# A mixture-of-experts stage that works on each expert's own token list, in place of all tokens through all experts

## The chip, the cores and the metric

The kernel runs on one core of a Trainium2 chip. Its time is the device time of one execution, in microseconds. Three runs of the kernel before gave 4616.42, 4617.96 and 4627.95 us (median 4617.96). One further execution was recorded by the hardware profiler, and the rows shown come from it.

## The reference

The input `x` is 16 sequences of 256 tokens with 128 channels (4096 tokens), with a context of 1601 rows per sequence. Four residual blocks follow each other:

```python
x = x + cross_and_causal_attention(layernorm(x), ctx)      # part a, 16 heads of 8
x = x + dense_moe(layernorm(x))                            # part b, 8 experts, gated
x = x + cross_attention(layernorm(x), ctx)                 # part c
x = x + block_forward(layernorm(x))                        # parts d and e
```

`block_forward` is causal self-attention with rotary embedding (part d), and then the mixture of experts that is part e:

```python
capacity = ceil(2.0 * N / E)                               # N = 4096, E = 8: 1024
gates = softmax(flat @ Wgate); _, top_inds = top_k(gates, 2)
pos = cumsum(mask, axis=0) * mask - 1                      # place of a token in its expert's list
keep = (pos < capacity) & mask
hmid = gelu(exp_in @ W1[e] + b1[e]); exp_out = hmid @ W2[e] + b2[e]   # 128 -> 512 -> 128
moe[token] += exp_out[e, place] * gate                     # only for kept pairs
```

So each token goes to its two best experts, each expert takes at most 1024 tokens in token order, and a pair that comes too late is dropped.

## The kernel before

Token `n` lies on partition `n % 128`; there are 32 tiles of 128 tokens (`TILES`). Each engine has its own program, and semaphores order them. Between phases all five engines meet (`phase_end`, L191: a drain, a signal and a wait for five signals). The DMAs are issued by SyncE (SP in the profile) on one queue.

The parts run one after the other: a, b, c, d, e. A part with attention has a phase of layernorm and projections (`proj_*`), for a and c one that builds keys and values of the context (`ctx_*`), and one of attention (`attn_*`). Parts b and e have projections, gates (`gates_*`) and experts (`ffn_*`).

**Attention (a, c, d).** A unit of work is a quad q: four heads of one sequence, 64 quads in all. TensorE makes scores with queries on the partitions (units "S"), VectorE takes their row maxima (L873, L877), GpSimd splits each maximum into three bf16 parts (`m_parts`, L1006 to L1017), TensorE transposes them (event "Mb", L813), and VectorE copies them into `mrow` (L906). In parts a and c, SyncE then loads `mrow` beside the queries (`m_load`, L1050 to L1058). TensorE makes the scores again, transposed (units "T", `t_half` L730), ScalarE takes the exponential (L849) into a ring of four slots `p_ring`, and TensorE multiplies by the values (`pv_unit`, L776). A fixed order of these events, the same list for all engines, is written by `attn_plan` (L604): in every quad the two units on the causal diagonal come last, and the value product of a unit is issued two units after its scores. The causal mask enters as matmuls: L713 to L716 add `mask_qk` to the scores of the maxima, and in `t_half` two matmuls per half unit (L747 to L749) add `mask_kq` to the transposed scores, 16 a quad in parts a and d.

SyncE loads the queries and keys of the quad four ahead (`quad_loads`, L1033) as soon as the scores of the present quad are done.

**Part e.** After layernorm and logits, `gates_dve` (L1108) runs a chain of small VectorE instructions on 128 x 256 values (32 tiles times 8 experts), each waiting for the one before: softmax, the two best experts, the running count of each expert (two matmuls, L1174 and L1175, and a doubling sum over tiles), and a gate that is zero for an expert that does not take the token. TensorE and VectorE then add the second bias times the gates to `x` (L1177 to L1188, L1153 to L1160). After that `ffn_*` runs 8 experts; for each, 8 chunks of 512 tokens, and for each chunk four slices k of the hidden layer:

- `up` (L1243): three fp32r matmuls (high and low parts of weights and tokens) of 512 columns into one bank,
- ScalarE's Gelu over 512 columns (L1297),
- `down` (L1232): four fp32 matmuls of 128 tokens each, recorded as eight instructions,
- after the fourth slice, four VectorE instructions that add the result times the gate to `x` (L1338).

All 4096 tokens go through all 8 experts; the gate makes most of the products zero. At the end SyncE stores `x` (L1474).

## Time and profile before

| what | value |
|---|---|
| runs | 4616.42, 4617.96, 4627.95 us |
| the profiled execution: its own time / its span in the trace | 4622.37 / 4620.7 us |
| busy: TensorE, VectorE, ScalarE, GpSimd | 87%, 71%, 61%, 7% of the span |
| part a, d, e in the span | about 500 to 1700, 3690 to 4124, 4124 to 4620.7 us |
| TensorE clock granted over the span | 0.949 of full speed |

The span is what the trace covers; the execution's own time is 1.7 us longer. Busy shares are means over stages with different limits, so a stage is read from its own stretch of the trace.

### The profile page before, as it was taken

To read this page: it belongs to the slowest core of one execution; us is meant where nothing else is said; L and a number is where in the kernel's file an instruction comes from. 1 tells how busy PE (TensorE), PEld (TensorE's weight loads), DVE (VectorE), ACT (ScalarE), POOL (GpSimd) and SP (SyncE) were. 2 spreads that over 40 slices of the span, in tenths; PEclk is the share of its full clock that TensorE was granted. 3 is DMA by queue.
4 is the path that set the end of the run, shared out by engine and by line. 5 is a ranking of instruction groups with operands and counts; after the bars stand their busy time and mean duration, and the time that the engine had idled before them with its cause. 6 is when DMAs were issued, how large, how long until landed. Compare 5 with 4: busy or idle time off the path is not lost. (4 is left out here: it accounts for less than half of the span.)

```text
span 4620.7 us, 106572 instructions
## 1 busy us (share of the span) xinstructions
PE 4034.0 (87%) x42180; PEld 2366.1 (51%) x42180; DVE 3270.6 (71%) x5044; ACT 2812.0 (61%) x5320; POOL 325.3 (7%) x1217
## 2 busy tenths in 40 slices
PE   3769999999999979999955999999999659978999
PEld 1524444444444458888833333333333236657998
DVE  7468888888888845555555899999999675563222
ACT  3547777777777743333344788888888624433554
POOL 3000000000000000000000000000000001110000
PEclk9879999999999979999977999999999879988999
DMA  5853333323333210000069223232332131120000
GB/s 163 272 140 55 58 55 58 53 53 62 51 54 59 41 56 1 0 0 0 3 184 243 46 53 58 49 58 52 54 59 46 42 122 42 42 77 1 0 0 19
DMA packets 276094, 286.75 MB, mean 62 GB/s; under 512 B 31236, under 2 KB 216280, under 8 KB 274776
## 3 DMA queue, kind: packets, MB, share of 16 engines
q1 hardware_dynamic: 275672, 280.86, 27.0%
q8 instruction: 297, 4.87, 0.5%
q14 instruction: 125, 1.02, 0.1%
HBM read 172.05 MB, written 107.52 MB: 61 GB/s over the span
## 5 line engine op out<-in xcount | busy, mean ns | idle before, releaser
L849 ACT ACTIVATE arenaA<-psum 128x512 f32<-128x512 f32 (+2 forms) x3840 | 2028.1, 582 | 690.4 <-PE psum L755 460.3
L873 DVE TENSOR_REDUCE mp<-psum 128x2 f32<-128x802 f32 x2048 | 1975.9, 991 | 258.4 <-PE psum L704 219.0
L704 PE MATMUL psum<-kst,arenaA 48*128 48x401 bf16 x4096 | 1041.8, 343 | 133.3 <-DVE mp L873 74.9
L793 PE MATMUL psum<-arenaA,arenaB 128*32 128x256 f32 x13312 | 1065.5, 391 | 59.9 <-ACT osb L857 59.8
L755 PE MATMUL psum<-arenaA,kst 51*128 51x256 bf16 (+1 forms) x6656 | 1053.8, 274 | 2.3 <-ACT arenaA L849 2.3
L755 PEld LDWEIGHTS psum<-arenaA,kst 51*128 51x128 bf16 (+1 forms) x6656 | 397.9, 96 | 633.2 <-ACT arenaA L849 562.1
L1238 PEld LDWEIGHTS psum<-arenaA,arenaB 128*128 128x128 f32 x4096 | 535.3, 191 | 45.3 <-ACT arenaB L1297 1.6
L1238 PE MATMUL psum<-arenaA,arenaB 128*128 (+1 forms) x4096 | 539.1, 274 | 0.9 <-ACT arenaB L1297 0.8
L704 PEld LDWEIGHTS psum<-kst,arenaA 48*128 48x128 bf16 x4096 | 322.9, 94 | 315.8 <-DVE mp L873 221.1
L793 PEld LDWEIGHTS psum<-arenaA,arenaB 128*32 128x32 f32 x13312 | 265.7, 108 | 397.3 <-ACT arenaA L849 219.0
L1292 ACT ACTIVATE arenaB<-psum,stat 128x512 f32<-128x512 f32 x256 | 175.9, 687 | 358.8 <-PE psum L1247 358.8
L1363 DVE SCALAR_TENSOR_TENSOR arenaB<-psum,stat,arenaB 128x512 f32<-128x512 f32 x256 | 191.6, 749 | 281.2 <-ACT arenaB L1292 272.0
L1245 PE MATMUL psum<-xl,wh 128*128 128x512 f32 x768 | 347.0, 452 | 6.6 <-DVE xl L1323 6.6
L877 DVE TENSOR_REDUCE mps<-psum 128x6 f32<-128x768 f32 x256 | 239.5, 956 | 106.7 <-PE psum L715 106.4
L1247 PE MATMUL psum<-xh,wh 128*128 128x512 f32 x768 | 303.8, 396 | 0.0
L1246 PE MATMUL psum<-xh,wl 128*128 128x512 f32 x768 | 301.2, 392 | 0.0
L1297 ACT ACTIVATE arenaB<-psum,stat 128x512 f32<-128x512 f32 x256 | 175.8, 687 | 189.8 <-PE psum L1247 189.1
L1323 DVE TENSOR_TENSOR xl<-xnT,xh 128x512 fp32r<-128x512 f32 x128 | 87.9, 687 | 255.9 <-ACT xh L1276 255.9
L748 PE MATMUL psum<-mask_kq,sel 64*128 64x128 bf16 x2048 | 232.4, 216 | 0.0
L745 PE MATMUL psum<-arenaA,kss 51*128 51x256 bf16 (+3 forms) x1024 | 222.4, 249 | 0.1
L715 PE MATMUL psum<-mask_qk,sel 64*128 64x128 bf16 x2048 | 211.6, 219 | 0.0
L474 PE MATMUL psum<-arenaB,wkv 128*128 128x401 f32 (+1 forms) x256 | 109.1, 575 | 95.7 <-DVE arenaB L516 53.9
(166 smaller groups left out, 4145.7 us busy)
## 6 DMA issues: line engine op xcount, KB each, us to landing
kx_d<-arenaB SPq DMA_DIRECT2D x96, 400.2 KB
kst<-kx_d SPq DMA_DIRECT2D x256, 150.1 KB
kst<-kx_d SPq DMA_DIRECT2D x256, 100.1 KB
vx_d<-arenaB SPq DMA_DIRECT2D x32, 768.0 KB
arenaB<-vx_d SPq DMA_DIRECT2D x32, 768.0 KB
arenaB<-in_ctxT SPq DMA_DIRECT2D x32, 400.2 KB, 5.3
kst<-kx_d SPq DMA_DIRECT2D x256, 50.0 KB
qs_d<-arenaB SPq DMA_DIRECT2D x48, 256.0 KB, 3.5
```

What stands on the lines that cost most here:

```text
L704: return pe.matmul(psum[:, bank, 0:SC], qst[rows, g, hp, qt * P:(qt + 1) * P], kst[rows, g, hp, k0:k0 + SC], start=True, stop=True)
L745: pe.matmul(ps[:, hp, :], kss[rows, g, hp, own * P:(own + 1) * P], qss[rows, g, hp, own * P:T], start=(hp == 0), stop=False, skip_group_ch ...
L748: last = pe.matmul(ps[:, hp, 0:P], sel64[half64, h, :], mask_kq[half64, h, :], start=False, stop=bool(c.cross) and hp == 1 and h == 1, ski ...
L755: last = pe.matmul(ps[:, hp, :], kst[rows, g, hp, t * P:t * P + m], qst[rows, g, hp, :], start=True, stop=True)
L793: last = pe.matmul(psum[32 * j:32 * j + VC, 6, 0:T], vq[0:m, g % 2, t, j, :], pr[0:m, je, :], start=(t == 0), stop=(t == KT - 1), skip_gro ...
L849: act.activation(p_ring[0:m, grp % 4, 2 * e:2 * e + 2, 0:n], psum[0:m, t_bank(c, q, u, e), 0:2 * n].rearrange("p (j q) -> p j q", j=2), AC ...
L873: dve.tensor_reduce(mp[:, par, qt, hp:hp + 3:2, quarter], psum[:, bk:bk + 2, 0:SC], AX.X, ALU.max, negate=True).then_inc(s.s_free, 1)
L877: dve.tensor_reduce(mps[:, par, :, hp:hp + 3:2].rearrange("p a e -> p e a"), psum[:, bk:bk + 2, 0:3 * P].rearrange("p e (a n) -> p e a n", ...
L1238: last = pe.matmul(psum[:, 4 + ch % 2, t * C:(t + 1) * C], f_h[q % 4][:, t * P:(t + 1) * P], w_out[:, one(e), k, :].rearrange("p e c -> p ...
L1245: pe.matmul(psum[:, bank, :], wh[:, k, m, :], xl[:, r, :], start=True, stop=False)
L1246: pe.matmul(psum[:, bank, :], wl[:, k, m, :], xh[:, r, :], start=False, stop=False)
L1247: pe.matmul(psum[:, bank, :], wh[:, k, m, :], xh[:, r, :], start=False, stop=True).then_inc(done, 1)
```

## The change

In part e the loop over all tokens and all experts is replaced. `moe_gates_dve` computes, after the same softmax, choice and count, the slot `e * 1024 + place` of each of a token's two pairs. `moe_dispatch` has GpSimd scatter the token rows (128 channels, the token's number, the key of its second expert and two gates: 132 words) into a list `xe_d` in DRAM with 64 indirect DMAs of 128 rows. Then 32 tiles of 256 slots (four per expert) are loaded, turned, put through the same two layers, scaled by the gate, and scattered by GpSimd with another 64 indirect DMAs into `ye_d` in DRAM, two rows per token. When all have landed, SyncE loads `ye_d` (4 MB) in four pieces, VectorE adds both rows of each token to `x`, and `x` is stored in four pieces. The lists are filled beforehand by two DMAs on SyncE's queue in part c (quads 8 and 16): an unused slot holds a row number out of range, and `ye_d` holds zeros.

In parts a and d the mask matmuls of `t_half` go: GpSimd sets the entries above the diagonal to zero after the exponential (`mask`), and the value product of a diagonal unit waits for that (`p_masked`).

The rows of part e's layernorm are 132 words apart (`xn_of`), the second bias comes spread over all partitions (512 KB in place of 4 KB), and some small tiles are set up by GpSimd at the start. The diff, cut to its core:

```diff
-                    pe.matmul(ps[:, hp, :], kss[rows, g, hp, own * P:(own + 1) * P], qss[rows, g, hp, own * P:T],
-                              start=(hp == 0), stop=False, skip_group_check=True)
-                    for h in range(2):
-                        last = pe.matmul(ps[:, hp, 0:P], sel64[half64, h, :], mask_kq[half64, h, :], start=False,
-                                         stop=bool(c.cross) and hp == 1 and h == 1, skip_group_check=True)
+                    last = pe.matmul(ps[:, hp, :], kss[rows, g, hp, own * P:(own + 1) * P], qss[rows, g, hp, own * P:T],
+                                     start=(hp == 0), stop=bool(c.cross) and hp == 1, skip_group_check=True)
                     if not c.cross:
                         last = pe.matmul(ps[:, hp, :], pick[half64, hp, e, :], mrow[half64, g % 2, own * P:T],
                                          start=False, stop=(hp == 1), skip_group_check=True)
...
+                own, t, m, n = seg(c, u)
+                if own is None:
+                    pe.wait_ge(s.p_ready, q * c.NT + 2 * u + 2)
+                else:
+                    pe.wait_ge(s.p_masked, 2 * q + own + 1)
...
+            def mask(q, own):
+                pool.wait_ge(s.p_ready, q * c.NT + 2 * (KT * c.cross + own) + 2)
+                diagonal = p_ring[:, (q * c.NG + KT * c.cross + own) % 4, :, 0:P]
+                pool.affine_select(out=diagonal, in_=diagonal, compare_op=ALU.is_ge, fill=0.0, base=0,
+                                   pattern=[[0, 4], [1, P]], channel_multiplier=-1).then_inc(s.p_masked, 1)
...
+            for q in range(NQ4):
+                if q + 1 < NQ4:
+                    m_parts(q + 1)
+                if c.self_ and not c.cross:
+                    mask(q, 0)
+                if q + 1 < NQ4:
+                    if q:
+                        pool.wait_ge(s.pv_done, q * c.NG)
+                    copies(q + 1)
+                if c.self_:
+                    if c.cross:
+                        mask(q, 0)
+                    mask(q, 1)
...
                 quad_loads(b + 1, g)
+                if c.name == "c" and q == 8:
+                    sp.dma_start(xe_d.rearrange("(p n) w -> p n w", p=P),
+                                 fill[:, :].unsqueeze(1).to_broadcast([P, E * CAP // P, RW])).then_inc(filled, 16)
+                if c.name == "c" and q == 16:
+                    sp.dma_start(ye_d.rearrange("(p n) c -> p n c", p=P),
+                                 fill[:, 0:C].unsqueeze(1).to_broadcast([P, 2 * TOK // P, C])).then_inc(filled, 16)
...
+            link(tt(r_c, psum[:, 0, 0:256].rearrange("p (t e) -> p t e", e=E), src, ALU.add))
+            link(dve.tensor_scalar(r_a, r_c, float(CAP), FAR, ALU.is_gt, ALU.mult))
+            link(dve.scalar_tensor_tensor(r_c, rank[:, :, :], -float(CAP), r_c, ALU.mult, ALU.add))
+            link(tt(r_c, r_c, r_a, ALU.add))
+            for one, place, j in ((r_1, r_p1, 0), (r_2, r_p2, 1)):
+                link(tt(r_b, one, r_c, ALU.mult))
+                link(dve.tensor_reduce(place, r_b, AX.X, ALU.add))
+                dve.tensor_scalar(slot_of[:, j, :], place, float(E * CAP - 1), None, ALU.add).then_inc(s.placed, 1)
+            link(tt(r_1, r_1, L, ALU.mult))
+            link(dve.tensor_reduce(r_g1, r_1, AX.X, ALU.add))
+            dve.tensor_copy(xr[:, :, C + 2], r_g1).then_inc(s.placed, 1)
+            link(tt(r_2, r_2, L, ALU.mult))
+            link(dve.tensor_reduce(r_g2, r_2, AX.X, ALU.add))
+            dve.tensor_tensor(xr[:, :, C + 3], r_g2, r_g1, ALU.subtract).then_inc(s.placed, 1)
...
+            pool.wait_ge(s.placed, PLACED)
+            pool.wait_ge(filled, 32)
+            for t in range(TILES):
+                for j in range(2):
+                    pool.indirect_dma_start(xe_d, bass.IndirectOffsetOnAxis(slot_of[:, j, t:t + 1], 0), xr[:, t, :], None,
+                                            bounds_check=E * CAP - 1, oob_is_err=False).then_inc(s.sent, 16)
...
+            sp.wait_ge(s.sent, 16 * 2 * TILES)
+            for t in range(MT):
+                r = t % 4
+                if t >= 4:
+                    sp.wait_ge(s.turned, t - 3)
+                    sp.wait_ge(s.row, t - 3)
+                sp.dma_start(xt[:, r], xe_d[256 * t:256 * (t + 1)].rearrange("(h p) w -> p h w", p=P)).then_inc(s.loaded[r], 16)
+            for r in range(4):
+                sp.wait_ge(s.scattered[r], 32 * (MT // 4))
+            rows = ye_d.rearrange("(t p j) c -> p t j c", p=P, j=2)
+            for i in range(4):
+                sp.dma_start(yl[:, 8 * i:8 * i + 8], rows[:, 8 * i:8 * i + 8]).then_inc(s.yl[i], 16)
+            for i in range(4):
+                sp.wait_ge(s.added, 2 * i + 2)
+                sp.dma_start(out_dram[:, 8 * i:8 * i + 8, :], x3[:, 8 * i:8 * i + 8, :]).then_inc(loaded, 16)
+                count["in"] += 16
+            sp.wait_ge(loaded, count["in"])
...
+            def up(t, k):
+                q, e, r = FC * t + k, t // 4, t % 2
...
+                to = psum[:, q % 2, 0:256]
+                pe.matmul(to, wh[:, k, e % 2, :], xl[:, r, 0:256], start=True, stop=False)
+                pe.matmul(to, wl[:, k, e % 2, :], xh[:, r, 0:256], start=False, stop=False)
+                pe.matmul(to, wh[:, k, e % 2, :], xh[:, r, 0:256], start=False, stop=True).then_inc(s.g, 1)
...
+            def down(t, k):
+                q, e = FC * t + k, t // 4
+                pe.wait_ge(s.h, q + 1)
+                if k == 0 and t >= 2:
+                    pe.wait_ge(s.sum, t - 1)
+                for h in range(2):
+                    last = pe.matmul(psum[:, 4 + t % 2, h * C:(h + 1) * C], m_h[q % 4][:, h * P:(h + 1) * P], w_out[:, e, k, :],
+                                     start=(k == 0 and h == 0), stop=(k == FC - 1), skip_group_check=True)
+                last.then_inc(s.o, 1)
...
+            for t in range(MT):
+                for k in range(FC):
+                    up(t, k)
+                    if k == 1 and t + 1 < MT:
+                        turn(t + 1)
+                    if k:
+                        down(t, k - 1)
+                    elif t:
+                        down(t - 1, FC - 1)
+            down(MT - 1, FC - 1)
...
+            def scale(t):
+                r = t % 4
+                act.wait_ge(s.sum, t + 1)
+                act.wait_ge(s.row, t + 1)
+                if t >= 4:
+                    act.wait_ge(s.scattered[r], 32 * (t // 4))
+                for h in range(2):
+                    act.activation(yo[:, r, h, :], fo[:, t % 2, h, :], ACT.Copy, scale=gain[:, r, h:h + 1]).then_inc(s.y, 1)
...
+            for t in range(MT):
+                e = t // 4
+                for k in range(FC):
+                    q = FC * t + k
+                    act.wait_ge(s.g, q + 1)
+                    if q >= 4:
+                        act.wait_ge(s.o, q - 3)
+                    act.activation(m_h[q % 4], psum[:, q % 2, 0:256], ACT.Gelu, bias=b1s[:, 0, e, k:k + 1]).then_inc(s.h, 1)
+                    if t % 4 == 1 and e + 1 < E:
+                        w_high(e + 1, k)
+                    if k == 1 and t:
+                        scale(t - 1)
+                    if k == 2 and t + 1 < MT:
+                        x_high(t + 1)
+            scale(MT - 1)
...
+            def x_low(t):
+                dve.wait_ge(s.turned, t + 1)
+                if t >= 2:
+                    dve.wait_ge(s.xlo, t - 1)
+                    dve.wait_ge(s.g, FC * (t - 1))
+                dve.tensor_scalar(xa[t % 2], psum[:, 6 + t % 2, 0:256], colv[:, 2:3], colv[:, 3:4], ALU.mult, ALU.add)\
+                   .then_inc(s.xa, 1)
+                dve.wait_ge(s.xhi, t + 1)
+                dve.tensor_tensor(xl[:, t % 2, 0:256], xa[t % 2], xh[:, t % 2, 0:256], ALU.subtract).then_inc(s.xlo, 1)
...
+            def slots(t):
+                r, key = t % 4, float(E - t // 4)
+                dve.wait_ge(s.loaded[r], 16 * (t // 4 + 1))
...
+                dve.scalar_tensor_tensor(gain[:, r, :], second, key, xt[:, r, :, C + 3], ALU.is_equal, ALU.mult)\
+                   .then_inc(s.gain, 1)
+                dve.scalar_tensor_tensor(row_of[:, r, :], second, key, xt[:, r, :, C], ALU.is_equal, ALU.add)\
+                   .then_inc(s.gain, 1)
+                dve.wait_ge(s.gain, 2 * t + 2)
+                dve.tensor_tensor(gain[:, r, :], gain[:, r, :], xt[:, r, :, C + 2], ALU.add).then_inc(s.row, 1)
...
+            def total(t):
+                dve.wait_ge(s.o, FC * (t + 1))
+                if t >= 2:
+                    dve.wait_ge(s.y, 2 * (t - 1))
+                dve.tensor_tensor(fo[:, t % 2], psum[:, 4 + t % 2, 0:256].rearrange("p (h c) -> p h c", h=2),
+                                  b2f[:, t // 4, :].unsqueeze(1).to_broadcast([P, 2, C]), ALU.add).then_inc(s.sum, 1)
+            for k in range(FC):
+                w_low(0, k)
+            x_low(0)
+            for t in range(MT):
+                if t:
+                    total(t - 1)
+                slots(t)
+                if t % 4 == 2 and t // 4 + 1 < E:
+                    for k in range(FC):
+                        w_low(t // 4 + 1, k)
+                if t + 1 < MT:
+                    x_low(t + 1)
+            total(MT - 1)
+            for i in range(4):
+                ts = slice(8 * i, 8 * i + 8)
+                dve.wait_ge(s.yl[i], 16)
+                for j in range(2):
+                    if j:
+                        dve.wait_ge(s.added, 2 * i + 1)
+                    dve.tensor_tensor(x3[:, ts, :], x3[:, ts, :], yl[:, ts, j, :], ALU.add).then_inc(s.added, 1)
...
+        def moe_pool(pool, c):
+            s = c.mo
+            for t in range(MT):
+                r = t % 4
+                pool.wait_ge(s.row, t + 1)
+                pool.wait_ge(s.y, 2 * t + 2)
+                for h in range(2):
+                    pool.indirect_dma_start(ye_d, bass.IndirectOffsetOnAxis(row_of[:, r, h:h + 1], 0), yo[:, r, h, :], None,
+                                            bounds_check=2 * TOK - 1, oob_is_err=False).then_inc(s.scattered[r], 16)
```

## Rows read from the trace of the kernel before

**Rows 1.** Stretches of part e: length, busy by engine (count), granted clock, DMA share, GB/s.
```profile
4124.00:4166.00 42.00, 20.70 (x96) 20.17 (x96) 29.05 (x33) 12.27 (x17) 8.82 (x1) 0.52 0.40 151
4166.00:4199.00 33.00, 16.77 (x100) 13.56 (x100) 22.78 (x49) 1.70 (x2) 0.00 (x0) 0.60 0.00 1
4199.00:4612.00 413.00, 408.12 (x2816) 373.77 (x2816) 121.32 (x369) 217.77 (x361) 0.00 (x0) 0.99 0.00 0
```

**Rows 2.** Groups by shape, 4060 to 4622: count, busy us, mean ns, idle before and releaser.
```profile
L1297 ACT ACTIVATE arenaB<-psum,stat 128x512 f32<-128x512 f32 x256 | 175.8, 687 | 189.8 <-PE psum L1247 189.1 <-ACT stat L1284 0.7
...
L1276 ACT ACTIVATE xh<-xnT 128x512 fp32r<-128x512 f32 x64 | 39.8, 622 | 0.0
...
L1279 ACT ACTIVATE wh<-arenaA 128x128 fp32r x24 | 7.2, 299 | 0.0
```

**Rows 3.** One slice of the expert loop: start us, length us, instruction.
```profile
4604.29 0.47 PE L1245 MATMUL psum<-xl,wh 128*128 128x512 f32 x1
...
4604.60 0.39 PE L1246 MATMUL psum<-xh,wl 128*128 128x512 f32 x1
...
4605.07 1.05 PE L1238 MATMUL psum<-arenaA,arenaB 128*128 128x128 f32 x8
...
4605.88 0.47 PE L1245 MATMUL psum<-xl,wh 128*128 128x512 f32 x1
```

**Rows 4.** VectorE in the gates of part e: start us, length us.
```profile
4166.03 0.42 DVE L1118 TENSOR_REDUCE arenaB<-osb 128x32 f32<-128x256 f32 x1
...
4175.59 0.43 DVE L1134 TENSOR_TENSOR osb<-osb,arenaB 128x256 f32<-128x256 f32 x1
...
4183.11 0.43 DVE L1150 TENSOR_TENSOR osb<-osb,arenaB 128x256 f32<-128x256 f32 x1
```

**Rows 5.** GpSimd's groups over the whole span: count, busy us, mean ns, idle before.
```profile
L985 POOL COPY arenaB<-arenaB 128x384 f32<-128x384 f32 x128 | 64.3, 503 | 215.5 <-DMA arenaB<-vx_d 185.9 <-PE psum L793 29.5
L990 POOL COPY arenaB<-arenaA 128x64 f32<-128x64 f32 x128 | 30.0, 234 | 26.2 <-PE psum L790 26.2
...
L1491 POOL TENSOR_SCALAR_AFFINE_SELECT ident<-ident 128x128 f32<-128x128 f32 x1 | 0.3, 292 | 0.2 <-POOL ident L1490 0.2
```

**Rows 6.** What SyncE waited for, 4100 to the end: total us, times, longest.
```profile
SPq L82 <- DMA out_x<-x: 8.3, 1, 8.3
```

**Rows 7.** DMA issues by tile: count, size, median us from issue to landing.
```profile
arenaA<-qs_d SPq DMA_DIRECT2D x256, 48.0 KB, 1.9
```

**Rows 8.** GpSimd and VectorE side by side in part e's layernorm.
```profile
4142.10 8.82 POOL L1529 TENSOR_TENSOR x<-x,arenaB 128x4096 f32<-128x4096 f32 x1 [28.24 <-DVE arenaB L224]
...
4143.67 8.34 DVE L231 TENSOR_TENSOR arenaB<-arenaB,stat 128x1024 f32<-128x1024 f32 x1
...
4153.94 1.23 DVE L231 TENSOR_TENSOR arenaB<-arenaB,stat 128x1024 f32<-128x1024 f32 x1
```

**Rows 9.** Part a: GpSimd at two quads, VectorE on the diagonal, with idle time before.
```profile
1007.09 0.20 POOL L1011 CAST mpt<-mx 128x16 bf16<-128x16 f32 x1 [20.30 <-DVE mx L894]
...
1027.73 0.20 POOL L1011 CAST mpt<-mx 128x16 bf16<-128x16 f32 x1 [18.82 <-DVE mx L894]
...
1023.30 0.99 DVE L873 TENSOR_REDUCE mp<-psum 128x2 f32<-128x802 f32 x1 [0.51 <-PE psum L704]
1024.71 1.82 DVE L877 TENSOR_REDUCE mps<-psum 128x6 f32<-128x768 f32 x2 [0.42 <-PE psum L715]
```

**Rows 10.** Part d: TensorE's transpose of the maxima in two quads following each other.
```profile
3880.46 0.27 PE L813 MATMUL psum<-ident,mpt_own 128*128 128x128 bf16 x2 [0.45 <-POOL mpt_own L1017]
...
3885.58 0.27 PE L813 MATMUL psum<-ident,mpt_own 128*128 128x128 bf16 x2 [0.45 <-POOL mpt_own L1017]
```

**Rows 11.** Part c: SyncE's DMA issues, start us and length us.
```profile
3408.35 0.32 SPq L1042 DMA_DIRECT2D arenaA<-qx_d  x1
3414.30 1.46 SPq L1057 DMA_DIRECT2D arenaA<-mrow  x2
...
3425.29 0.31 SPq L1042 DMA_DIRECT2D arenaA<-qx_d  x1
```

More of the change, by code:

```diff
@@ L68 @@
 CAP = 1024
+RW = C + 4
+FAR = 1.0e6
 EPS = 1e-5
@@ L174, in build @@
         res_d = scratch("res_d", [P, TILES, C], F32)
+        xe_d = scratch("xe_d", [E * CAP, RW], F32)
+        ye_d = scratch("ye_d", [2 * TOK, C], F32)
+        fill, twice = sb("fill", [P, RW]), sb("twice", [P, TILES])
+        filled = sem("filled")
         res = arenaB[:, 8192:12288]
@@ new lines, in build, with moe_sems @@
+        b2f = kflat[:, 0:2 * E * C].bitcast(F32).rearrange("p (e c) -> p e c", e=E)
+        def moe_sems(n):
+            class r:
+                dve, act, pe = sem(n + "_mg_dve"), sem(n + "_mg_act"), sem(n + "_mg_pe")
+                placed, sent = sem(n + "_mo_placed"), sem(n + "_mo_sent")
+                loaded = [sem(f"{n}_mo_loaded{i}") for i in range(4)]
+                scattered = [sem(f"{n}_mo_scattered{i}") for i in range(4)]
+                turned, xa, xhi, xlo = (sem(n + "_mo_" + k) for k in ("turned", "xa", "xhi", "xlo"))
+                whi, wlo = sem(n + "_mo_whi"), sem(n + "_mo_wlo")
+                g, h, o = sem(n + "_mo_g"), sem(n + "_mo_h"), sem(n + "_mo_o")
+                gain, row, sum, y = (sem(n + "_mo_" + k) for k in ("gain", "row", "sum", "y"))
+                yl = [sem(f"{n}_mo_yl{i}") for i in range(4)]
+                added = sem(n + "_mo_added")
+            return r
@@ new lines, in build, with moe_gates_act, moe_gates_pe @@
+        PLACED = 5
+        FOUND = 5 + 6 + 5 + 1
+        def moe_gates_act(act, c):
+            act.wait_ge(c.mo.dve, 2)
+            act.activation(r_b, r_a, ACT.Exp).then_inc(c.mo.act, 1)
+        def moe_gates_pe(pe, c):
+            s = c.mo
+            pe.wait_ge(s.dve, FOUND)
+            m = r_m.rearrange("p t e -> p (t e)")
+            pe.matmul(psum[:, 0, 0:256], upper[:, :], m, start=True, stop=True).then_inc(s.pe, 1)
+            pe.matmul(psum[:, 1, 0:256], ones[:, :], m, start=True, stop=True).then_inc(s.pe, 1)
```

169 lines of the change are left out of this document (145 added, 24 removed).

## The prediction

> **What bounds the kernel now.** I read the stretches of part e first, then the groups by shape in it, the timeline of one slice, and last the waits on the diagonal of parts a and d. The expert loop is 413 us long and TensorE is busy in 408 of them at a granted clock of 0.99, the 2.4 GHz level [rows 1]: it is TensorE's stage, and VectorE (121 us) and ScalarE (218 us) wait in it. One slice takes 4605.88 - 4604.29 = 1.59 us, and 8 experts x 8 chunks x 4 slices x 1.59 = 407 [rows 3]. Ahead of the loop lie 42 us of layernorm and logits and 33 us of gates, in which TensorE is half busy at a clock of 0.52 to 0.60, so partly at the 1.2 GHz level [rows 1]. Part e with the store takes 4620.7 - 4124 = 497 us. In part a a quad takes 1027.73 - 1007.09 = 20.6 us, and on the diagonal VectorE waits 0.51 and 0.42 us for TensorE [rows 9]. In part d a quad takes 5.12 us, and once in it TensorE waits 0.45 us for GpSimd [rows 10].
>
> **Part e, step by step.** Layernorm and logits stay: 42 us. Rows 132 words apart change no instruction's count, and the 0.5 MB of second bias is loaded while they run.
>
> Gates. The chain runs from 4166.03 to 4183.54, 17.5 us, with links of 256 elements every 0.46 us (0.43 and a handoff) [rows 4]. It loses the product with the mask (0.46), the capacity test and the last product (0.33 and 0.46), and gains a short copy (0.2), then ten links of 256 elements, one scalar operation (0.33) and four short ones (0.2): 17.5 - 1.25 + 0.2 + 4.6 + 0.33 + 0.8 = 22.2. The transposes and second-bias matmuls that fill the rest of the 33 us go.
>
> Dispatch. 64 indirect DMAs follow each other on GpSimd with nothing beside them, since the first tile may be loaded only when all have landed. No row shows an indirect DMA. From below, 128 rows at the rate of the last store (4096 rows of 512 B in 8.3 us) are 0.26 us [rows 6], about GpSimd's price for one small instruction (0.23 to 0.29) [rows 5]. From above, the dearest DMA issue shown is 0.73 us, for which the issuer writes no row addresses itself [rows 11]; I allow four times that, 2.9, since here a program on GpSimd reads 128 indices and writes a source and a destination for each. I take 1.3, nearer to the issue row than to the end: 64 x 1.3 = 83, plus 1.9 for the last to land [rows 7], 85 us. The ends are 19 and 188.
>
> The Trainium skill has a price that no row shows: "DMA: Bandwidth & Descriptors", section "Anatomy of one DMA — SWDGE (gpsimd) path", gives about 2.0 us fixed for a GpSimd DMA plus bytes over 436 GB/s. As an estimate by that page, 64 blocks of rows in series would be 64 x 2.15 = 138 us and the time 55 us longer than forecast; the page speaks of one DMA to its end, and these don't wait for each other.
>
> Start of the loop: load 1.9 [rows 7], transpose, affine step, high and low parts, first slice, some of it at 1.2 GHz: 5 us.
>
> The loop: 32 tiles of 256 slots. Of the slice in [rows 3], the second and third fp32r matmul take 0.235 us each and the first 0.31; 0.213 of it is 512 columns at 2.4 GHz. With 256 columns I put 0.13 each and keep the 0.075 by which the first is dearer: 0.46. The eight fp32 instructions take 0.81, half of them 0.41. Four slices are 3.5, and two transposes 0.2: 3.7 us for TensorE. What ends last in a tile is the way to the next one: Gelu of the third slice (0.687 less 0.215 for half the columns, the step from 128 to 512 in ScalarE's copies [rows 2], gives 0.47), then the high part of the next tile (0.41), VectorE's subtraction (0.43 [rows 4]), and four handoffs of 0.1: 1.7, against 0.41 + 0.46 + 0.41 = 1.3 of TensorE's work left. So 0.4 of waiting, and 0.2 for weight splits and scaling in ScalarE's order: 4.3 us. ScalarE needs 4 x 0.47 + 0.41 + 3 x 0.30 = 3.2, hidden. GpSimd's two scatters are 2 x 1.3 = 2.6, hidden; the cover is gone from 2.15 us a scatter. 32 x 4.3 = 138, with ends at 32 x 3.7 = 118 and 186 (scatters of 2.9).
>
> Tail. The last scaling 1.0, two scatters 2.6, landing 1.9; 4 MB loaded at the rate of the last store, 16.6 [rows 6]; two additions of 1.23 [rows 8] for the last piece, 2.5; the last 0.5 MB stored, 3.5. Together 28, of which the old store was 8.3.
>
> Part e becomes 42 + 22 + 85 + 5 + 138 + 28 = 320, 177 less than 497.
>
> **Masks in parts a and d.** 16 matmuls of 128 columns a quad go, at 128 / 2.4 GHz = 0.053 us each 0.85 us. In part a VectorE's idle 0.93 us on the diagonal is what they can give back; matmuls of the other kind run beside some of them, so I take 0.55 a quad, 64 x 0.55 = 35 (ends 0 and 54). GpSimd's mask is 512 elements: the copies of 64 and 384 (0.234 and 0.503) give 0.84 ns an element, and the select of 128 costs what a copy does (0.292), so 0.61 [rows 5]. It lies between exponential and value product, two units apart in the order, about 1.3 us in part a; with handoffs it fits, at up to about 1 us. Behind a waiting mask on GpSimd stand the maxima of the next quad, needed ten units later in part a and two later in part d. In part d the wait for GpSimd takes up most of what TensorE saves [rows 10]: 0.2 a quad, 12 us (ends -10 and 54). Together 47.
>
> **Fills in part c.** 4.3 and 4.2 MB on SyncE's queue, at the rate of [rows 6] 17.4 us each, behind the quad's loads and ahead of `m_load`. A quad takes 16.94 us there; the loads are all issued at 3408.7 and `m_load` at 3414.3 [rows 11]. With the fill, `m_load` lands at about 3408.7 + 1 + 17.4 + 1.9 = 3429, and the next quad wants it at about 3422.5: 6 us late, twice, 12 us (ends 0 and 35).
>
> Other small tiles at the start are hidden or under 1 us.
>
> Sum against the profiled execution: 4622.4 - 177 - 47 + 12 = 4410. The median of the runs is 4.4 lower: 4406.
>
> **The rivals.**
> - Dear scatters, 2.4 us: dispatch + 70, and the loop becomes GpSimd's, 32 x (4.8 - 4.3) = 16: 4492. For it: work for each row on an engine that costs 0.2 us for anything [rows 5]. 0.14.
> - Cheap scatters, 0.6 us, the price of a SyncE issue [rows 11]: - 45, 4361. 0.12.
> - Slower than before: the scatters decide from 64 (x - 1.3) + 32 (2x - 4.3) = 212, x = 3.4 us each, 27 ns a row. At 4 us dispatch is 256 and the loop GpSimd's at 8 us a tile: + 173 + 118, 4697. Against it, the DMA engines themselves move a row in 2 ns [rows 6]; for it, no row bounds the address work. 0.08, of which 0.02 falls near no change.
> - A port: in part e VectorE's sum of 1024 elements took 8.34 us beside GpSimd's 8.82 us instruction, and 1.23 us alone [rows 8]. If a scatter blocks the subtraction of two SBUF tiles in the same way, each tile's chain is up to 1.3 us longer: 32 x 1.3 = 42, 4448. 0.09. The Trainium skill, "SBUF — State Buffer", section "SBUF: two separate sides", says the port pair of VectorE and GpSimd is an exclusive lock, also against a VectorE operation with two SBUF inputs; [rows 8] agree, but no run here shows it for an indirect DMA.
> - The clock: TensorE waits in every tile and falls to 1.2 GHz, as it partly is where it is half busy [rows 1]. 3.7 us become about 7.0 and hide the other waits: 32 x 2.7 = 86, 4492. 0.04; 3.7 of 4.3 us busy speaks against it.
> - Masks late: GpSimd's select is over 1 us and costs 0.3 us a quad in both parts in place of a gain: 47 + 38 = 85, 4491. 0.07.
> - The forecast, 4406: 0.46.
>
> **How the numbers follow.** About 0.3% (14 us) is what a measurement of this kernel can tell from no change. All cases but one lie over 100 us below the time before: faster 0.92; the slow case leaves slower 0.06 and same 0.02. The range takes in the cheap scatters with some more from the masks and ends just above the dear ones: 4310 to 4505. Outside are scatters above 2.5 us and two costs at once.
>
> **What would show it.** Right: no L748-like group; 64 GpSimd DMAs in a row at 1.3 us with TensorE idle, about 85 us; a loop of about 138 us with TensorE ahead and ScalarE second; a tail of 28 us with the DMAs busy; quads of about 20.1 us in part a and 4.9 in part d; two gaps of 6 us in part c. Wrong: GpSimd as releaser of ScalarE or SyncE in every tile (dear scatters), long VectorE subtractions in the loop (the port), a granted clock near 0.5 there, or TensorE waiting for GpSimd's masks.

## The result, and the profile after

| | before | after |
|---|---|---|
| median of the runs | 4622.09 us (4 runs, 4616.42 to 4627.95) | 4431.78 us (4 runs, 4405.65 to 4442.00) |
| ratio, with its 95% interval | | 0.9579 (0.956 to 0.9598) |
| the profiled execution: own time / span | 4622.37 / 4620.7 us | 4423.35 / 4421.6 us |

The change saves 4.2%. The forecast was 4406, with a range of 4310 to 4505: 26 us below the median, and the sum for the profiled execution, 4410, is 13 us below its 4423. The other 13 us lie between executions: the profiled one was 8.4 us below the median of after, where the forecast carried over the 4.4 us by which it was above that of before. The runs of after lie 36 us apart, those of before 12. The faster a run of after was, the higher its mean granted clock: 0.932 at 4405.65 us, 0.927 at 4423.35, 0.921 at 4440.22, 0.917 at 4442.00. Why the clock differs is one of the questions below.

First the page of after. TensorE is busy in 84% of the span (87% before), GpSimd in 14% (7%). In PEclk, the granted clock in 40 slices, the last three digits, 5, 6 and 8, are new: the end of part d, and part e up to the loop. The last row is the new mask.

```profile
PE 3693.7 (84%) x38180; PEld 2026.9 (46%) x38180; DVE 3212.0 (73%) x4905; ACT 2695.4 (61%) x5216; POOL 615.9 (14%) x1602
...
PEclk9879999999999988999988799999999997899568
...
L1035 POOL TENSOR_SCALAR_AFFINE_SELECT arenaA<-arenaA 128x512 f32<-128x512 f32 x256 | 163.0, 637 | 910.9 <-ACT arenaA L861 900.3
```

**Stages.** Part a is counted from the start of the span. SyncE's first loads mark where the other parts begin: part b at 1652.58 before and 1620.69 after, the attention of part c at 2506.00 and 2474.63, its end at 3667.05 and 3657.22, the attention of part d at 3786.80 and 3776.92, part e at 4124.23 and 4110.83.

| stage | before | after | difference | forecast |
|---|---|---|---|---|
| part a | 1652.6 | 1620.7 | -31.9 | -35 |
| part c, attention | 1161.1 | 1182.6 | +21.5 | +12 |
| part d, attention | 337.4 | 333.9 | -3.5 | -12 |
| part e, with the store | 496.5 | 310.8 | -185.7 | -177 |

The rest differs by 0.5 us, and the four sum to the 199 us between the two spans.

Part a answers to [rows 9]: GpSimd's first instruction for the maxima, in two quads of after that follow each other.

```profile
1010.63 0.20 POOL L1023 CAST mpt<-mx 128x16 bf16<-128x16 f32 x1 [2.42 <-DVE mx L906]
...
1030.75 0.20 POOL L1023 CAST mpt<-mx 128x16 bf16<-128x16 f32 x1 [2.42 <-DVE mx L906]
```

A quad takes 20.12 us against 20.64. The first quad's instruction starts at 293.6 us in both kernels, the last one's at 1615.4 before and 1583.6 after, so the whole gain of part a lies in its quads.

Part e answers to [rows 1]: five stretches of after, with length, each engine's busy time (and count), granted clock, DMA share and GB/s. They are layernorm and logits, gates, dispatch, loop with its start, tail.

```profile
4110.80:4152.50 41.70, 20.71 (x96) 20.18 (x96) 28.89 (x32) 12.28 (x17) 8.82 (x1) 0.50 0.43 164
4152.50:4175.60 23.10, 2.05 (x4) 1.18 (x4) 16.14 (x47) 1.70 (x2) 0.24 (x1) 0.50 0.00 1
4175.60:4262.60 87.00, 0.00 (x0) 0.00 (x0) 0.00 (x0) 0.00 (x0) 62.47 (x64) 0.50 0.07 22
4262.60:4394.60 132.00, 122.43 (x960) 115.15 (x960) 58.79 (x224) 93.93 (x255) 63.33 (x61) 0.97 0.17 46
4394.60:4421.60 27.00, 0.00 (x0) 0.00 (x0) 10.21 (x9) 0.69 (x2) 2.92 (x3) 0.56 0.77 243
```

In the third row only GpSimd works: 64 scatters in 87 us, TensorE at 0. In the fourth TensorE is busy in 122.4 of 132 us at 0.97, so the loop is its stage as [rows 1] showed of the old loop, and GpSimd's 63 us lie beside it. What it waits for once the first tile has come, with total, times and longest:

```profile
PE psum L1572 <- DVE xl L1661: 6.0, 15, 1.5
```

The scatters of the dispatch as a group: ns (least, median, most), first and last start, and us to landing.

```profile
L1526 POOL DMA_INDIRECT xe_d<-arenaB x64: 969/974/1158, 4175.6 to 4256.3; - x64
...
DMA to landing us min/median/max: 2.1/2.1/2.5
```

Each takes 0.97 us, and from one to the next it is (4256.3 - 4175.6) / 63 = 1.28 us; 1.3 was taken between ends of 0.26 and 2.9.

One step from tile to tile in the loop of after, all engines: start, length.

```profile
4318.37 0.47 ACT L1635 ACTIVATE arenaB<-psum,b1s 128x256 f32<-128x256 f32 x1
...
4318.74 0.41 ACT L1614 ACTIVATE xh<-arenaB 128x256 fp32r<-128x256 f32 x1
...
4318.97 0.64 PE L1582 MATMUL psum<-arenaA,arenaB 128*128 128x128 f32 x4
...
4319.18 0.43 DVE L1661 TENSOR_TENSOR xl<-arenaB,xh 128x256 fp32r<-128x256 f32 x1 [0.93 <-ACT xh L1614]
4319.23 1.22 POOL L1712 DMA_INDIRECT ye_d<-arenaB  x1 [1.28 <-ACT arenaB L1623]
4319.66 0.39 PE L1572 MATMUL psum<-xl,wh 128*128 128x256 f32 x1
```

From the start of Gelu to the first matmul of the next tile is 4319.66 - 4318.37 = 1.29 us, and TensorE works until 4319.61 of it: in this step it does not wait.

The fills: SyncE's issues in part c around the first one, and the landing of both (KB, us).

```profile
2674.40 0.32 SPq L1069 DMA_DIRECT2D arenaA<-qx_d  x1
2674.76 1.80 SPq L1110 DMA_DIRECT2D xe_d<-fill  x1
2680.34 13.96 SPq L1084 DMA_DIRECT2D arenaA<-mrow  x2
2695.58 0.32 SPq L1069 DMA_DIRECT2D arenaA<-qx_d  x1
```

```profile
xe_d<-fill SPq DMA_DIRECT2D x1, 4224.0 KB, 26.0
ye_d<-fill SPq DMA_DIRECT2D x1, 4096.0 KB, 16.8
```

The issue of `mrow`'s two loads takes 13.96 us behind the fill, 1.46 in [rows 11]. TensorE's waits in part c have a row that before has not (total, times, longest), and behind each of the two waits stands a stretch at half clock (columns as above):

```profile
PE psum L764 <- DMA arenaA<-mrow: 15.2, 2, 12.5
```

```profile
2690.80:2711.30 20.50, 10.13 (x73) 3.63 (x73) 6.08 (x9) 5.14 (x10) 1.38 (x6) 0.50 0.60 105
2847.90:2858.10 10.20, 10.01 (x73) 3.63 (x73) 5.96 (x9) 5.01 (x10) 1.38 (x6) 0.50 0.37 67
```

Part d in three stretches of after, columns as above: the whole, a steady piece, and the last 40 us.

```profile
3776.90:4110.80 333.90, 284.82 (x3936) 173.70 (x3936) 184.29 (x416) 144.99 (x321) 143.21 (x451) 0.90 0.14 40
4000.00:4060.00 60.00, 50.75 (x772) 31.40 (x768) 36.33 (x82) 28.27 (x64) 27.87 (x89) 1.00 0.16 44
4070.00:4110.00 40.00, 37.86 (x302) 21.19 (x298) 12.57 (x31) 12.28 (x27) 11.13 (x31) 0.50 0.04 11
```

At a clock of 1.0 TensorE is busy in 50.75 of 60 us; from 4070 on it has the 1.2 GHz level, is busy in 37.9 of 40 us, and the quads are longer. GpSimd's first instruction for a quad's maxima shows by how much: every fourth quad in the steady piece, then two neighbours at the lower clock.

```profile
3904.63 0.19 POOL L1023 CAST mpt_own<-mx 128x8 bf16<-128x8 f32 x1 [0.91 <-DVE mx L906]
...
3923.88 0.19 POOL L1023 CAST mpt_own<-mx 128x8 bf16<-128x8 f32 x1 [0.91 <-DVE mx L906]
...
4074.13 0.19 POOL L1023 CAST mpt_own<-mx 128x8 bf16<-128x8 f32 x1 [2.67 <-DVE mx L906]
...
4081.07 0.19 POOL L1023 CAST mpt_own<-mx 128x8 bf16<-128x8 f32 x1 [1.52 <-DVE mx L906]
```

(3923.88 - 3904.63) / 4 = 4.81 us a quad, against 5.12 in [rows 10], and 6.94 at half clock. So in part d the gain of the masks and a loss by the clock nearly cancel.

### The profile page after: what moved, and what is told of

It is laid out like the page before. It is cut to its first block and busy times, and to the rows that moved or that the text cites. A ratio compares the mean times of both kernels' runs of the same rounds, so it can differ in the third digit from the quotient of the medians.

```text
span 4421.6 us, 98145 instructions
## 1 busy us (share of the span) xinstructions
PE 3693.7 (84%) x38180; PEld 2026.9 (46%) x38180; DVE 3212.0 (73%) x4905; ACT 2695.4 (61%) x5216; POOL 615.9 (14%) x1602
## 5 line engine op out<-in xcount | busy, mean ns | idle before, releaser
L764 PE MATMUL psum<-arenaA,kst 51*128 51x256 bf16 (+1 forms) x6656 | 1059.4, 275 | 17.6 <-DMA arenaA<-mrow 15.2
L1325 ACT ACTIVATE arenaB<-psum,stat 128x512 f32<-128x512 f32 x256 | 176.4, 689 | 358.4 <-PE psum L1280 358.4
L1035 POOL TENSOR_SCALAR_AFFINE_SELECT arenaA<-arenaA 128x512 f32<-128x512 f32 x256 | 163.0, 637 | 910.9 <-ACT arenaA L861 900.3
L1271 PEld LDWEIGHTS psum<-arenaA,arenaB 128*128 128x128 f32 x2048 | 267.7, 191 | 21.3 <-DVE arenaB L1396 0.5
L1271 PE MATMUL psum<-arenaA,arenaB 128*128 (+1 forms) x2048 | 269.6, 274 | 0.0
L1278 PE MATMUL psum<-xl,wh 128*128 128x512 f32 x512 | 224.8, 439 | 3.5 <-DVE xl L1356 3.5
L1280 PE MATMUL psum<-xh,wh 128*128 128x512 f32 x512 | 201.6, 394 | 0.0
L1279 PE MATMUL psum<-xh,wl 128*128 128x512 f32 x512 | 200.9, 392 | 0.0
L757 PE MATMUL psum<-arenaA,kss 51*128 51x256 bf16 (+3 forms) x1024 | 189.7, 253 | 0.0
L1023 POOL CAST mpt<-mx 128x16 bf16<-128x16 f32 (+1 forms) x128 | 25.0, 195 | 1137.4 <-DVE mx L902 948.2
L320 PE MATMUL psum<-ident,arenaB 128*128 128x128 f32 x160 | 34.9, 388 | 146.5 <-DVE arenaB L242 141.0
```

Of the source, the lines that this page charges most:

```text
L764: last = pe.matmul(ps[:, hp, :], kst[rows, g, hp, t * P:t * P + m], qst[rows, g, hp, :], start=True, stop=True)
L1271: last = pe.matmul(psum[:, 4 + ch % 2, t * C:(t + 1) * C], f_h[q % 4][:, t * P:(t + 1) * P], w_out[:, one(e), k, :].rearrange("p e c -> p ...
L1278: pe.matmul(psum[:, bank, :], wh[:, k, m, :], xl[:, r, :], start=True, stop=False)
L1279: pe.matmul(psum[:, bank, :], wl[:, k, m, :], xh[:, r, :], start=False, stop=False)
L1280: pe.matmul(psum[:, bank, :], wh[:, k, m, :], xh[:, r, :], start=False, stop=True).then_inc(done, 1)
```

## The experiments

The theory: part e is right by its own terms; the masks gain more in part d than forecast, and TensorE's longer waits there are followed at changing moments by a fall of its clock, which takes the gain back; the fills cost their waits and a fall of the clock behind each. In each experiment the changed kernel is edited; diffs are against it. Own times are compared with the kernel before, run on the same chip.

**Fills in part b.**

```diff
+                if n == "b":
+                    sp.dma_start(xe_d..., fill...).then_inc(filled, 16)
+                    sp.dma_start(ye_d..., fill...).then_inc(filled, 16)
-                if c.name == "c" and q == 8: ...
-                if c.name == "c" and q == 16: ...
```

> The two fills of the lists are issued in part b, after its weights, where SyncE has nothing to do for 580 us; nothing else differs from the changed kernel. Theory: part c is 21.6 us longer than in the kernel before (1182.6 against 1161.0 from the first key load of its attention to its end) because each fill makes the loads of the maxima late twice (15.2 us of TensorE's waits for mrow) and the granted clock falls to 0.5 behind each of them (20.5 and 10.2 us). Then part c takes 1161 again with the clock at 1.0 throughout, part b is unchanged, and the time is 21 us below the changed kernel, about 4410. Rival 1: only the waits go and the clock falls in part c all the same: 12 to 15 us. Rival 2: the fills cost what they cost wherever they lie (8.5 MB beside part b's work): no difference.

Measured: 4392.29 us (median of 5; 4383.21 to 4410.42), ratio 0.9511 (0.9488 to 0.9534). Part c is at 1159.8 us:

```profile
2479.40:3639.20 1159.80, 1077.03 (x12384) 423.33 (x12384) 1022.90 (x1248) 908.01 (x1729) 92.58 (x387) 0.98 0.30 53
```

All 22 us of part c come back, so rival 1 falls. The waits for `mrow` are 15.2 of them; the other 7 are put down to the two stretches at half clock by subtraction, since the edit takes away both at once. Rival 2 can be true to a small part only: up to SyncE's first load of part c, part b took 654.0 to 656.1 us in the three kernels that have the fills in it, and 648.7 to 653.6 in all others, whose part b is the same code. The ratio's gain on the changed kernel is 0.7%, about 31 us, and the intervals do not overlap; the median is 18 us below the 4410 expected. What part c does not account for, 9 us, is not assigned: the runs still lie 27 us apart, and in part d the clock fell in this kernel too.

**Part d with its mask matmuls.**

```diff
+                        for h in range(2):
+                            pe.matmul(ps[:, hp, 0:P], sel64[half64, h, :], mask_kq[half64, h, :], ...)
...
-                if c.self_ and not c.cross:
-                    mask(q, 0)
...
```

> Part d alone has its mask matmuls back (16 of 128 columns a quad) and no GpSimd masks; part a keeps the GpSimd masks, part e the lists. Theory (the clock): without the matmuls a quad of part d takes 4.81 us in place of 5.12, but TensorE waits more in it (busy 0.85 in place of 0.905), and the granted clock falls to 0.5 at some moment, which differs from run to run, and stays there to the end of the part; quads then take 6.9 us. With the matmuls back the clock stays at 1.0 from the 320 us before the end on, part d takes 337 us as in the kernel before, and the runs lie closer together than the 37 us of the changed kernel; the median is 0 to 8 us below the changed kernel. Rival (GpSimd's masks gain and the fall of the clock is a matter of the one profiled run): the median is about 15 to 20 us above the changed kernel.

Measured: 4422.78 us (5 runs, 4419.02 to 4426.15), ratio 0.9572 (0.9559 to 0.9586). The ratio is the changed kernel's within both intervals, but the runs lie 7 us apart instead of 36. Part d takes 337.3 us, and from 3850 on the clock is 1.00 (below). The gain that GpSimd's masks bring in part d is lost again on average, as the theory has it.

**GpSimd's masks, and matmuls of zeros beside them.**

```diff
+                        for h in range(2):
+                            pe.matmul(ps[:, hp, 0:P], sel64[half64, h, :], mask_kq[half64, h, :], ...)
...
+            pool.affine_select(out=mask_kq..., fill=0.0, ...)
```

> GpSimd's masks stay in part d, and the 16 mask matmuls of a quad are put back as well, with a mask of zeros, so that they add nothing to the scores: TensorE has the work of the kernel before, GpSimd and the waits that of the changed one. Theory (the clock follows what TensorE does): the clock stays at 1.0 to the end of part d, a quad takes 5.1 to 5.3 us, and part d 337 to 350. Rival (the fall has to do with GpSimd's masks or their waits, not with TensorE's own work): the clock falls in part d here as well, and part d takes over 350.

Measured: 4424.54 us (5 runs, 4420.84 to 4425.57), ratio 0.9577 (0.9564 to 0.9591). Part d takes 336.4 us. From 3850 to its end, in this kernel and then in the one before it:

```profile
3850.00:4109.10 259.10, 232.88 (x3860) 155.27 (x3855) 142.71 (x324) 113.39 (x252) 112.30 (x346) 1.00 0.14 38
```

```profile
3850.00:4114.50 264.50, 238.21 (x3954) 159.16 (x3954) 146.51 (x333) 115.75 (x259) 50.04 (x252) 1.00 0.14 38
```

GpSimd does twice the work in the first and the clock stays: its masks are not what makes it fall. The runs lie 5 us apart. On the same chip, the runs of the two kernels without these matmuls in part d (the early fills, and the work in the dispatch below) lay 27 and 36 us apart, so the spread does not come with the chip.

**Work for TensorE where it waits.** In part d of the changed kernel TensorE waits 0.7 us for the maxima's bank in two of four quads. There, and only there, this kernel has five matmuls that nobody reads.

```diff
+                    if not c.cross and q % 4 in (1, 2) and at >= 3:
+                        pe.wait_ge(s.p_ready, at - 2)
+                        for _ in range(5):
+                            pe.matmul(psum[:, (4, 5, 7)[at % 3], 0:2 * P], ident16[:, :], nothing[:, :], ...)
...
```

> The changed kernel, and in part d, in two of every four quads, five matmuls of 256 columns of zeros ahead of the wait for the maxima's bank, where TensorE stands still for 0.68 us in just these quads; they go into the bank that the next transposed scores overwrite, and nothing reads them. They are 0.53 us of work in the 0.68. Theory (the clock follows TensorE's waiting in part d): busy share back from 0.85 to about 0.90, the clock stays at 1.0 to the end of the part, a quad takes 4.8 to 4.9 us and part d 320 to 326 in every run; the median is 4405 to 4415 and the runs lie within 12 us of each other, where those of the changed kernel lay 37 apart. Rival 1: the filler costs its own time (the wait only moves): part d 337, as with the mask matmuls. Rival 2: the clock falls all the same: median as the changed kernel's, runs as far apart.

Measured: 4406.14 us (5 runs, 4402.35 to 4412.64), ratio 0.9535 (0.952 to 0.9549); median, spread (10 us) and, in the one profiled execution, part d, 322.3 us, as the theory had them. From 3850 on the clock is 0.98, with two dips of 3.4 us and no fall that stays:

```profile
3771.70:4094.00 322.30, 290.78 (x4096) 179.62 (x4096) 184.63 (x416) 144.53 (x321) 142.05 (x451) 0.96 0.15 41
3850.00:4094.00 244.00, 223.00 (x3140) 136.62 (x3136) 140.97 (x320) 111.42 (x249) 108.80 (x341) 0.98 0.14 39
```

TensorE's waits over 100 us (3900 to 4000), in the changed kernel and in this one: the first row of the former is gone, the others are as they were.

```profile
PE psum L825 <- DVE mps L889: 6.8, 10, 0.7
PE psum L721 <- DVE mps L889: 4.6, 16, 0.3
PE psum L721 <- DVE mrow L918: 3.1, 10, 0.5
```

```profile
PE psum L722 <- DVE mps L896: 4.3, 15, 0.3
PE psum L722 <- DVE mrow L925: 3.1, 10, 0.5
```

The added work made the kernel faster by 0.4%, the difference of the ratios 0.9579 and 0.9535, whose intervals do not overlap. The masks' gain in part d is 337.4 - 322.3 = 15 us, if the clock holds.

How often it does not hold: six profiled kernels have GpSimd's masks in part d and nothing in their place on TensorE. Their part d took 333.9 (the changed kernel), 330.7 (early fills), 320.7, 355.3, 340.3 and 322.7 us (the four that follow below, in order: warm, scatters twice, none, forms). In two of the six, those of 320.7 and 322.7 us, the clock stayed up; what decides the moment of a fall, no run here shows.

**TensorE at work during the dispatch.**

```diff
+            for _ in range(380):
+                pe.matmul(psum[:, 2, 0:512], ident16[:, :], mrow[:, :, :].rearrange("p g q -> p (g q)"), ...)
```

> TensorE executes 380 matmuls of 512 columns into an unused bank while GpSimd scatters the token rows; nothing waits for them. Theory: TensorE stands still for the 87 us of the dispatch, and the granted clock is 0.5 for the first 20 us of the expert loop (from 4262.6 to 4282.5); with work in the meantime the loop starts at 1.0 and its first five tiles take 3.9 us each in place of some 5: 5 to 8 us less in all. Rival: the clock falls back in the gap between the last of these matmuls and the first tile, or the start of the loop waits for loads and VectorE, not for TensorE: no difference (within 2 us).

Measured: 4413.15 us (5 runs, 4401.14 to 4437.21), ratio 0.9576 (0.9549 to 0.9602): no difference, as the rival had it. Part e takes 311.0 us, as before this edit (310.8). The matmuls ended 15 us before the loop, and the clock had fallen again by then:

```profile
4210.00:4220.00 10.00, 10.00 (x48) 4.58 (x47) 0.00 (x0) 0.00 (x0) 7.56 (x9) 1.00 0.02 3
4230.00:4240.00 10.00, 0.00 (x0) 0.00 (x0) 0.00 (x0) 0.00 (x0) 3.79 (x4) 0.50 0.02 2
```

**Scatters of the loop twice, and none.**

```diff
...
+                    pool.indirect_dma_start(yo_d, bass.IndirectOffsetOnAxis(row_of[:, r, h:h + 1], 0), yo[:, r, h, :], ...)
```

> Each scatter of the expert loop is issued twice, the second time into an unused tensor in DRAM: four a tile in place of two. Theory (the loop is TensorE's at 3.8 to 4.1 us a tile, mean 3.88, and hides 2 x 1.27 us on GpSimd; the cover is gone at 1.9 us a scatter): a tile takes 4 x 1.27 = 5.1 us, GpSimd becomes what ScalarE and SyncE wait for, the loop takes 32 x 1.2 = 39 us more and the tail 2.5 us more; part e takes 352 in place of 310.8. Rival (the price of 1.27 us holds only for a scatter that follows another, or the second write is hidden): part e below 325.

```diff
-                    pool.indirect_dma_start(ye_d, bass.IndirectOffsetOnAxis(row_of[:, r, h:h + 1], 0), yo[:, r, h, :], ...)
+                    pool.memset(fill[:, 2 * t + h:2 * t + h + 1], 0.0).then_inc(s.scattered[r], 16)
```

> The scatters of the expert loop are left out (GpSimd sets a small tile in their place), so no expert's result reaches the output. Theory: they are hidden, and nothing in the loop waits for them; a plain tile takes 3.78 us as before, and only the end is shorter, by the last two scatters and their landing, 2.6 + 2.1: part e 306 in place of 310.8. Rival 1 (scatters slow VectorE's subtraction of two SBUF tiles by a shared port): the loop is up to 42 us shorter. Rival 2 (their writes slow the loads of the lists): 5 to 15 us shorter.

Measured, one run each: part e takes 352.7 us with twice the scatters and 306.3 with none, for expected 352 and 306. The rows of the two, whole part e:

```profile
4129.40:4482.10 352.70, 152.97 (x1060) 145.07 (x1060) 116.16 (x310) 109.08 (x276) 197.18 (x194) 0.69 0.21 66
```

```profile
4115.80:4422.10 306.30, 145.20 (x1060) 136.64 (x1060) 114.01 (x310) 108.47 (x276) 75.67 (x130) 0.71 0.21 64
```

So two scatters a tile are fully hidden, apart from the last two, and four are not: the price of 1.27 us holds in the loop as in the dispatch. That the loop has room for 1.9 us a scatter is an estimate, half of its 3.88 us a tile; no run tried a scatter of that length.

**What a scatter's price depends on.**

```diff
+            for i in range(5):
+                m, n = (P, P, 64, 16, P)[i], (RW, 33, RW, RW, 2 * RW)[i]
+                for t in range(0, 16, 2):
+                    pool.indirect_dma_start(form_d[i], bass.IndirectOffsetOnAxis(slot_of[0:m, 0, t:t + 1], 0),
+                                            arenaB[0:m, t * RW:t * RW + n], None, ...)
```

> After the dispatch GpSimd issues five times eight more scatters into unused tensors in DRAM: 128 rows of 132 words as in the dispatch, 128 rows of 33 words, 64 rows of 132 words, 16 rows of 132 words, 128 rows of 264 words. What sets the 1.27 us from one scatter to the next? Theory 1 (the instruction's price, for all rows together): 1.2 to 1.3 in all five forms. Theory 2 (so much a row): 1.27, 1.27, 0.64 to 0.8, 0.3 to 0.5, 1.27. Theory 3 (bytes): 1.27, 0.4, 0.64, 0.2, 2.5. The forecast took 1.3 between a row's 10 ns and an issue's 0.7 us without saying which of these holds; by theory 2 fewer rows a scatter would cost the same in all, by theory 1 the number of scatters alone counts.

Measured, one of each form on GpSimd's timeline, in the order named:

```profile
4243.95 0.97 POOL L1533 DMA_INDIRECT form_d<-arenaB  x1 [0.30 <-issue]
...
4252.89 0.97 POOL L1533 DMA_INDIRECT form_d<-arenaB  x1 [0.30 <-issue]
...
4262.86 0.91 POOL L1533 DMA_INDIRECT form_d<-arenaB  x1 [0.30 <-issue]
...
4273.47 0.84 POOL L1533 DMA_INDIRECT form_d<-arenaB  x1 [0.31 <-issue]
...
4283.32 0.97 POOL L1533 DMA_INDIRECT form_d<-arenaB  x1 [0.30 <-issue]
```

With the 0.30 us between them the five forms come to 1.27, 1.27, 1.21, 1.15 and 1.27 us. A quarter or twice the bytes change nothing; an eighth of the rows saves 0.13 us, a little more than theory 1 allowed (1.2 to 1.3). Theories 2 and 3 fail by far: the number of scatters is nearly all that counts.

**Both repairs, and both with TensorE at work up to the loop.** The first has the fills in part b and the five matmuls in part d. The second has also 425 matmuls in the dispatch and 25 after the engines' meeting:

```diff
...
+            for _ in range(25):
+                pe.matmul(psum[:, 2, 0:512], ident16[:, :], mrow[:, :, :].rearrange("p g q -> p (g q)"), ...)
             turn(0)
```

> The fills in part b and the filler matmuls in part d, both as before. Theory (two causes that don't touch each other: late loads of the maxima in part c, the clock in part d): part c takes 1160, part d 322, part e 310, and the time is 21 us below that with the filler alone: 4385, with the runs within 12 us of each other. Rival (a part that begins earlier, or with a clock that has been at 1.0 for longer, falls elsewhere): the median stays at the 4392 of the early fills alone.

> As the kernel with early fills and filler, and TensorE works through the dispatch: 425 matmuls of 512 columns of an unused bank up to its end (380 had ended 15 us too soon), and 25 more after the meeting of the engines, up to the landing of the first tile. Theory (the clock of the loop's first tiles is bought by working until they come): the clock stays at 1.0 into the loop, the first tiles take 3.9 us each, and part e 304 to 308 in place of 310. Rival (the start of the loop waits for loads, ScalarE and VectorE): part e 310, or 1 to 2 more, since TensorE's first transposes stand behind the last of these matmuls.

Measured: 4388.59 us (5 runs, 4387.17 to 4403.38), ratio 0.9504 (0.949 to 0.9519), and 4393.34 us (4391.16 to 4399.31), ratio 0.9508 (0.9495 to 0.9521). The first is the fastest kernel of the study at the median, and 0.8% below the changed kernel by the ratios; its interval overlaps that of the early fills alone, from which it differs by part d (320.8 us for 330.7, one profiled execution each) and by runs that lie 16 us apart instead of 27, for an expected 12. Over the filler alone, which ran on another chip, it gains 18 us at the median and 14 by the ratios, for an expected 21. Its parts c, d and e:

```profile
2475.30:3634.80 1159.50, 1076.87 (x12384) 423.23 (x12384) 1022.56 (x1248) 908.04 (x1729) 92.51 (x387) 0.98 0.30 53
3754.30:4075.10 320.80, 288.04 (x4096) 178.25 (x4096) 184.51 (x416) 144.64 (x321) 142.79 (x451) 0.97 0.15 41
4075.10:4385.40 310.30, 145.13 (x1060) 136.57 (x1060) 114.04 (x310) 108.58 (x276) 137.75 (x130) 0.70 0.22 69
```

One of its five runs was 12 us over the next, at a lower mean clock (0.928 for 0.932 to 0.933). In which part its clock fell is not known, as that run has no profile; so a fall is not excluded, and that it is rarer is not shown by five runs. The second kernel's part e took 314.9 us, not 304 to 308. Its 25 matmuls and the transposes behind them, on the timeline:

```profile
4228.41 8.42 PE L1590 MATMUL psum<-mrow,ident 128*128 128x512 bf16 x25 [5.57 <-POOLq L202]
...
4236.67 0.38 PE L1563 MATMUL psum<-ident,arenaB 128*128 128x128 f32 x2
```

The clock fell in the 5.57 us ahead of them, so they took 8.4 us instead of 5.3 and the first tile stood behind them. The loop then ran at 1.00 from its start, but that bought less than the delay cost: the first transposes began 160.0 us after the start of part e, against 154.2 in the first kernel, and part e took 4.6 us more. The rival had this delay, sized at 1 to 2 us.

## Why the prediction was right, and where it was off

**Dispatch, right.** 87.0 us for 85: 64 x 1.28 and a landing of 2.1. The price that decided between gain and loss had no row before the change; it was chosen between two rows that left 0.26 to 2.9 us open, nearer to the issue row. That this was the side to lean to, the forms bear out: the price goes by the instruction and hardly by its rows. That 1.3 met 1.28 is luck; nothing in the rows named it. The Trainium skill, "DMA: Bandwidth & Descriptors", section "Anatomy of one DMA — SWDGE (gpsimd) path", gives about 2.0 us fixed for one DMA; the landing of 2.1 us agrees, and the spacing of 1.28 shows that in a row they overlap.

**Layernorm, gates and tail, right.** 41.7 for 42, 23.1 for 22, 27.0 for 28.

**The loop, right in kind, 11 us too dear.** Start and loop took 132.0 us for 5 + 138. TensorE's own work was sized well, 122.4 us for 32 x 3.7 = 118 and the start. The mis-sized term is the waiting of 0.6 us a tile, 19 us in all; TensorE waited 6.0. It was summed as a chain of 1.7 us against 1.3 of work left. The chain measures 1.29: on one engine there is no handoff of 0.1 (ScalarE's copy begins at 4318.74, before its Gelu ends at 4318.84). In the stretch from 4300 to 4322 us only the tiles that also split weights wait, 0.25 to 0.37 us.

**Masks in part a, right.** -31.9 for -35, 0.50 a quad for 0.55; the select took 0.637 us for 0.61. No run changes part a alone, so that the masks are the cause there rests on these rows.

**Masks in part d, the size wrong.** "0.2 a quad, 12 us" is 0.31 a quad while the clock is up. The whole part gains 15 us in the kernel with the filler and 3.5 in the profiled execution. "The clock" stood among the rivals, but for the loop of part e, where TensorE had less to do; it came in part d, where the prediction counted what TensorE saves and not what it does in that time. The edit with zeros, the one with the filler and the one with the matmuls back agree on it.

**Fills, 9.5 us too cheap.** The larger part of the error is a term that was not in the sum at all, the clock that falls behind the two waits: the waits came to 15.2 us for 12, and the other 6.3 of the 21.5 are left for the clock. The waits themselves were sized wrong twice. The step "17.4 us each" (by the rate of [rows 6] it is 17.1 and 16.6) fails for the list: its rows of 528 bytes landed after 26.0 us, the rows of 512 bytes in `ye_d` after 16.8. So TensorE waited 12.5 us for `mrow` the first time and 2.7 the second, not 6 and 6. The eight profiled kernels with the fills in part c agree: 25.1 to 26.3 us for the list and 16.6 to 17.5 for `ye_d`. That the width of the rows is the cause is argued from this; it was not tried.

The sum: 4410 + 3 (part a) + 9.5 (part c) + 8.5 (part d) - 8.7 (part e) + 0.5 = 4423. The errors partly cancel, so the total is better than its terms.

**Rivals.** Dear, cheap and slow scatters end with 1.28 us. GpSimd's masks are not late: in the whole execution TensorE's matmuls waited 0.8 us for them and its weight loads, which run beside matmuls, 3.9. In the loop the clock was up (1.00 from 4282.5 on), and the rival of the port failed: VectorE's subtraction took 0.43 us beside a scatter, and without scatters the loop was no shorter.

## What to carry to other kernels

An indirect scatter is priced by the instruction, here 1.28 us whatever its width and nearly whatever its rows (1.15 with 16): fill it up to all partitions, and count instructions. Where an engine's clock depends on what it does, work taken away from it is no sure gain: look at the clock of the stretch in several runs, and where runs lie further apart than before, suspect it first. A transfer that nobody waits for belongs where its queue is idle: behind it stands whatever that queue issues next.

## What the runs showed of the hardware that was not expected

A scatter that starts while VectorE subtracts two SBUF tiles is the one that is late. Of the 64 in the loop, 16 began inside such a subtraction (L1661) and took 1.22 us; the 48 others took 0.97 or 0.98. In the kernel with twice the scatters they begin at other moments: 13 that began inside a subtraction took 1.16 us (0.11 us into it) down to 0.97 (at its very start or end), the less the nearer the subtraction was to its end; 20 that began inside a VectorE instruction that reads PSUM (L1659, L1682 there) took 0.97. The prediction had it the other way round. The Trainium skill, "SBUF — State Buffer", section "SBUF: two separate sides", says that of GpSimd and a VectorE operation with two SBUF inputs, the one that starts first holds the shared ports and blocks the other, where GpSimd's operation reads SBUF; the scatter's 0.25 us agree in direction. Here it costs nothing, since the scatters are hidden.

That useless matmuls can pay was not expected either: part d took 320 to 322 us in the three profiled kernels with them in the waits, and 321 to 355 in the six with nothing in their place.
